# Expert stage: six buffers of gathered token rows instead of four

**Trace summary.** How to read it: one execution, slowest core, us unless ns; L and a number is a source line. 1 busy time by engine, 2 the same in 40 slices (tenths; PEclk the granted TensorE clock), 3 DMA queues, 4 the chain that set the end, 5 groups by cost and what they waited for, 6 DMA issues and landing times. The chain is left out here.

```text
span 2846.7 us, 48635 instructions
## 1 busy us (share of the span) xinstructions
PE 2595.4 (91%) x17264; PEld 2091.8 (73%) x17291; DVE 1696.1 (60%) x3810; ACT 1291.0 (45%) x3417; POOL 854.9 (30%) x852
## 2 busy tenths in 40 slices
PE   7899986799999899998999999999999994699895
PEld 5666754699998688887888888888888873355552
DVE  6767687834344766665766666666666657322221
ACT  4777776322223444444655555555555542121221
POOL 3344322000000555554322222222222220344443
PEclk9999998899999999999999999999999996899997
DMA  3110022300012555557512421421241158599976
GB/s 138 45 46 24 20 72 64 102 31 16 31 38 91 180 193 189 178 186 239 179 46 79 148 72 53 145 66 40 82 127 45 45 149 277 164 298 284 300 182 113
DMA packets 227279, 340.07 MB, mean 119 GB/s; under 512 B 24800, under 2 KB 111200, under 8 KB 226528
## 3 DMA queue, kind: packets, MB, share of 16 engines
q1 hardware_dynamic: 209728, 293.56, 32.4%
q0 software_dynamic: 14912, 39.85, 6.7%
q10 hardware_dynamic: 2400, 3.55, 0.4%
HBM read 230.56 MB, written 110.53 MB: 120 GB/s over the span
## 5 line engine op out<-in xcount | busy, mean ns | idle before, releaser
L2069 POOL TENSOR_SCALAR a_prob<-a_prob,a_rinv 128x640 f32<-128x640 f32 (+3 forms) x256 | 253.0, 988 | 742.5 <-DVE a_rinv L2231 742.5
L2221 DVE TENSOR_REDUCE a_mx<-a_s_ps 128x1 f32<-128x640 f32 (+3 forms) x256 | 262.2, 1024 | 248.3 <-PE a_s_ps L2141 242.3
L2093 ACT ACTIVATE a_probT<-a_t_ps 128x512 fp32r<-128x512 f32 (+3 forms) x512 | 237.2, 516 | 348.2 <-PE a_t_ps L2149 348.1
L2237 DVE TENSOR_TENSOR a_probT<-a_t_ps,a_probT 128x512 fp32r<-128x512 f32 (+3 forms) x512 | 276.7, 582 | 45.2 <-ACT a_probT L2093 44.4
L2084 ACT ACTIVATE a_prob<-a_s_ps,a_nb,a_rs 128x640 f32<-128x640 f32 (+3 forms) x256 | 268.0, 1047 | 9.7 <-DVE a_nb L2222 9.7
L137 PE MATMUL a_o_ps<-a_probT,a_v 128*128 128x256 f32 x832 | 244.4, 294 | 0.0
L138 PE MATMUL a_o_ps<-a_probT,a_v 128*128 128x256 f32 x832 | 232.7, 280 | 0.0
L139 PE MATMUL a_o_ps<-a_probT,a_v 128*128 128x256 f32 x832 | 232.3, 279 | 0.0
L2149 PE MATMUL a_t_ps<-kept_ident,a_prob 128*128 128x128 f32 x1664 | 225.2, 274 | 2.7 <-POOL a_prob L2069 2.7
L2149 PEld LDWEIGHTS a_t_ps<-kept_ident,a_prob 128*128 128x128 f32 x1664 | 194.4, 141 | 25.6 <-POOL a_prob L2069 3.3
L736 PE MATMUL a_bank<-kept_ident,a_prob 128*128 128x128 f32 x1024 | 161.5, 286 | 42.2 <-ACT a_prob L580 33.2
(11 more groups left out here) (307 smaller groups left out, 7084.8 us busy)
## 6 DMA issues: line engine op xcount, KB each, us to landing
expert_ring<-in_w_gate SPq DMA_DIRECT2D x64, 384.0 KB, 5.5
expert_ring<-in_w_up SPq DMA_DIRECT2D x64, 384.0 KB, 6.8
expert_ring<-in_w_down SPq DMA_DIRECT2D x64, 384.0 KB, 9.2
l_q_hi<-p_turned SPq DMA_DIRECT2D x64, 256.0 KB, 2.4
l_q_lo<-p_turned SPq DMA_DIRECT2D x64, 256.0 KB, 2.1
h_split<-l_q_hi SPq DMA_DIRECT2D x62, 256.0 KB, 3.1
h_split<-l_q_lo SPq DMA_DIRECT2D x62, 256.0 KB, 3.8
l_v_hi<-p_vs SPq DMA_DIRECT2D x32, 256.0 KB, 2.3
```

What stands on the lines that cost most here:

```text
L2069: pool.tensor_scalar(prob[:, k % 4, 0:w], prob[:, k % 4, 0:w], rinv[:, k % 4:k % 4 + 1], 1.0, ALU.mult, ALU.mult).then_inc(s["weighted"], 1)
L2093: act.activation(probT[0][:, pair % 2, i * 4:i * 4 + n, k % 2], t_ps[i][:, 0:n * P].rearrange("p (m n) -> p m n", n=P), ACT.Copy).then_inc ...
L2221: step(dve.tensor_reduce(mx[:, k % 4:k % 4 + 1], s_ps[:, k % 2, 0:w], AX.X, ALU.max))
L2237: dve.tensor_tensor(probT[1][:, pair % 2, i * 4:i * 4 + n, k % 2], t_ps[i][:, 0:n * P].rearrange("p (m n) -> p m n", n=P), probT[0][:, pai ...
```

**Timings so far.**

| | us |
|---|---|
| time before, median of 3 (lowest, highest) | 2859.92 (2855.34, 2863.37) |
| span of the profiled execution | 2846.7 |
| expert stage, first gather to the end of the span | 2435.9 to 2846.7 |
| PE busy in the span | 2595.4 (91%) |
| DVE, ACT, POOL busy | 1696.1, 1291.0, 854.9 |
| longest share of the chain that ended last, DMA e_xg<-token_table | 5% |

**Reference program.**

```python
E, K, F = (64, 8, 192)
CAP = 128
buf = jnp.zeros((E * CAP + 1, h), xf.dtype).at[dest].set(xf[slot_token])
xb = buf[:E * CAP].reshape(E, CAP, h)
gate = jnp.einsum('ech,ehf->ecf', xb, w_gate)
up = jnp.einsum('ech,ehf->ecf', xb, w_up)
hmid = jax.nn.silu(gate) * up
yb = jnp.einsum('ecf,efh->ech', hmid, w_down).reshape(E * CAP, h)
slot_out = yb[dest] * topk_w.reshape(-1)[:, None].astype(yb.dtype)
out = jnp.zeros((T, h), yb.dtype).at[slot_token].add(slot_out)
```

**Modification.** The buffers `xg` and their semaphores become six, six gathers are issued at the start, and after expert e has been scaled the gather of e+6 is issued, ahead of scatter e as before. The buffers `yw` stay four.

```diff
 AHEAD = 4
+GATHERS = 6
@@
-        xg = sb("xg", [P, AHEAD, ROW], F32)
+        xg = sb("xg", [P, GATHERS, ROW], F32)
@@
-        gathered = [sem(f"gathered{i}") for i in range(AHEAD)]
+        gathered = [sem(f"gathered{i}") for i in range(GATHERS)]
@@
                 def gather(e):
                     if e < E:
-                        pool.indirect_dma_start(xg[:, e % AHEAD], None, table[:],
+                        pool.indirect_dma_start(xg[:, e % GATHERS], None, table[:],
                                                 bass.IndirectOffsetOnAxis(ap=slots[:, e:e + 1], axis=0),
-                                                bounds_check=OUT_ROWS - 1, compute_op=ALU.bypass).then_inc(gathered[e % AHEAD], 16)
-                for e in range(AHEAD):
+                                                bounds_check=OUT_ROWS - 1, compute_op=ALU.bypass).then_inc(gathered[e % GATHERS], 16)
+                for e in range(GATHERS):
                     gather(e)
                 for e in range(E):
                     pool.wait_ge(s["scaled"], e + 1)
-                    gather(e + AHEAD)
+                    gather(e + GATHERS)
@@
-                        pe.wait_ge(gathered[e % AHEAD], 16 * (e // AHEAD + 1))
+                        pe.wait_ge(gathered[e % GATHERS], 16 * (e // GATHERS + 1))
@@
-                            mm = pe.transpose(x_ps[e % 2][:, k], xg[:, e % AHEAD, k:D:KC], c["ident"][:])
+                            mm = pe.transpose(x_ps[e % 2][:, k], xg[:, e % GATHERS, k:D:KC], c["ident"][:])
@@
-                    dve.tensor_scalar(yw[:, e % AHEAD], y_ps[e % 2][:], xg[:, e % AHEAD, D + e:D + e + 1], None, ALU.mult).then_inc(s["scaled"], 1)
+                    dve.tensor_scalar(yw[:, e % AHEAD], y_ps[e % 2][:], xg[:, e % GATHERS, D + e:D + e + 1], None, ALU.mult).then_inc(s["scaled"], 1)
```

**Predicted.** The loop of buffer reuse from gather to gather, not TensorE's work, was taken to bound the experts stage. Waits of 26.3 us less some 5 us put back gave 21 us: 2859.9 - 21 = 2839 us, between 2829 and 2855.

**After the run.** Change in run time: -1.1%.

With six buffers the kernel took 2826.91 us (median; 2822.21 to 2829.85), against 2857.63 us for the kernel before in the same series. The ratio is 0.9889, 95% interval 0.9871 to 0.9906: 31.7 us less, between 27 and 37 us.

What follows compares the result with a forecast made beforehand.

Steps and rivals of the forecast that it cites:

- The mechanism: Experts stage, while weights load: the loop of buffer reuse closes every second expert; gathers issued two experts earlier remove waits.
- 5 us put back for later landings: Experts stage: full DMA queues make gathers and scatters land later than 7.3 and 8.2 us; some 5 us of gain lost.
- the 26.3 us of waits: Experts stage: TensorE's 33.1 us of waits for gathers, less 6.8 us for the very first, can go.
- the ring of 17 slots that bears it: Experts stage, weight loads: with TensorE faster the weights fall behind, which the ring of 17 slots should bear.
- the waits also cost clock: Experts stage, TensorE: the prediction has no clock term; it counts only the waits, 26.3 us that can go.
- The way to the other side: Experts stage: weight backlog pushes scatter landings to 12.1 us, 6.05 us per expert, 2869 us; chance of slower 0.06.

**Why the prediction was wrong.**

The mechanism was right and the size too small: 21 us were forecast, 31.7 us (27 to 37) measured, and the time of 2827 us fell 2 us below the range of 2829 to 2855 us.

- **The cause of the gain**: with four buffers of gathered rows the reuse of a buffer (gather, turn of x, down product, scaling, next gather) closed a loop of 11.7 us over two experts, against 10.5 us of TensorE's work. With two buffers more the gathers are issued in time, and TensorE's waits for them fell from 33.1 us (32 times) to 6.7 us (once), as forecast. With six buffers but the gathers still four ahead the kernel took 2859.5 us, as before, so the lead did it; with five buffers and five ahead it took 2828.2 us, so one expert more was enough.
- **The first step that failed: 5 us put back for later landings.** The prediction took 5 us off the 26.3 us of waits, as full DMA queues would make gathers and scatters land later. Gathers did land later, by 0.2 us (7.3 to 7.5), scatters by 0.7 us (8.2 to 8.9). GpSimd waited for scatters, but TensorE waited for none of it: with five buffers a loop of 11.7 us would already be shared by three experts, 3.9 us each by estimate, against 5.25 us of TensorE, and with six by four. A term must name what would wait; this one did not. After the first gather TensorE waited for none, so the term measured nothing. Without any loads of weights in the stage the changed kernel took 2824.5 us, the same within the intervals. These alone would leave room for some us, but the stage of the profiled executions was no shorter without the loads either (382.0 us, 380.7 us with them).
- **Where the backlog went**: to the weight loads, which landed 25.2 us after issue instead of 8.9 us, and which SyncE in the end issued 28 us late. The prediction had this right, down to the ring of 17 slots that bears it. With the loads issued 12 experts later the kernel took 2856.1 us, 29 us more. The Trainium skill, page "DMA: Bandwidth & Descriptors", section "Queues, rings and completion order", says that each DMA engine takes turns between its queues packet by packet. The rows here fit that: loads in the queue with the long backlog land 16 us later, gathers and scatters in the other less than 1 us.
- **The second step that failed, by omission: the waits also cost clock.** The prediction priced a wait at its length and the lost clock at nothing. In the kernel before, the granted clock fell to 0.83 and 0.86 in two windows of 10 us, behind waits for gathers of 2.13 and 1.81 us; the down product behind each took 3.58 us instead of 1.88 us. TensorE's busy time in the stage went from 343.7 to 339.7 us for the same instructions, 4.0 us. Together with the waits, 26.4 + 4.0 = 30.4 us, this is the 30.1 us by which the stage became shorter. In the two other profiled kernels with four gathers ahead, all loads and TensorE's work unchanged it was 344.1 and 345.8 us; with five ahead it was 339.7 us, and with six ahead and each gather behind the scatter 340.4 us. The dips came in four of the five profiled kernels that kept four gathers ahead and all loads, and in none with five or six ahead; the fifth had its gaps partly filled with transposes added to TensorE. Four ahead without loads had neither waits nor dips.
- **The way to the other side**, scatters that land after 12.1 us and hold each expert to 6 us, didn't come near: 8.9 us, and an expert took 5.25 us.

Had the 5 us been left out and the 4 us been seen, the sum would have been 2859.9 - 30.3 = 2829.6 us. Of the 2.7 us that are left to the measured 2826.9 us, 2.3 us are the base: the kernel before took 2857.6 us in the series of the comparison, not 2859.9 us. A base and noise of that size decide on which side of 2829 us the time falls; the 9 us of the two terms are what was wrong.

**What to carry to other kernels.**

Find the loop that a ring of buffers closes, count how many items go round in it, and compare its time per item with the engine's; that says both that a buffer more helps and how many are enough (here one of the two). Before something is put back for contention, name the instruction that would wait and its reserve: loads into a ring of 17 slots could fall some 50 us behind here, 28 us before issue and over 20 us behind it, for nothing. Look at the issuing engine too: the time from issue to landing stopped growing at 25 us, while the issue itself fell ever further behind. And where waits are cleared off an engine, waits of a few tenths that were hidden behind them come onto the path: moving one transpose gave 2 to 3 us, not clear of zero, before the change and 15 us after it.

**What the runs showed of the hardware that was not expected.**

- With four gathers ahead, TensorE's waits of 1.81, 2.08, 2.11, 2.13, 2.64, 2.69 and 3.23 us were followed by the lower of its two clock levels (1.2 for 2.4 GHz) for some microseconds; waits of up to 1.77 us weren't, nor were those of 1.86, 1.90 and 2.85 us. A down product behind such a wait took up to 3.6 us instead of 1.9 us. With three buffers, where each expert waited for some 4 us, the mean granted clock was 0.81 and 0.82 over 400 us.
- The time from issue to landing of a gather isn't a constant of the transfer: 3.6 us without weight loads beside it, 7.3 us with them, and 5.8 us when it was issued 2 us later in the same loop, behind the scatter. Putting it there cost 8 us (1 to 15) instead of the 49 us that fixed latencies gave. With six buffers the same order made it 8.8 instead of 7.5 us; the cause of neither is shown.
- A load's issue can be what is late. In the changed kernel SyncE's three issuing instructions per expert took 0.3 to 0.5 us each at first and mostly 1 to 3 us, up to 6 us, from 2557 us on, when loads landed about 25 us after issue; loads then went out every 6.3 us.
- A row of TensorE's busy time can hold a wait: two down products of the same shape and count, 1.97 and 1.72 us until the next product, differed by a wait of 0.25 us for a copy on ScalarE. With the transpose that the copy reads moved forward, an expert took 5.00 us instead of 5.25 us; with other work put in its place, half of that work was free.
